# The last mixture of experts: each expert on its 160 places instead of on all tokens

### What is the reference?

```python
def _L3_ffn_ref(x, router_w, router_b, w1, b1, w2, b2):
    D_MODEL = 128
    D_HIDDEN = 512
    N_EXPERTS = 8
    TOP_K = 2
    CAPACITY_FACTOR = 1.25
    B, T, D = x.shape
    N = B * T
    E = N_EXPERTS
    capacity = max(1, math.ceil(N / E * CAPACITY_FACTOR))
    x_flat = x.reshape(N, D)
    logits = x_flat.astype(jnp.float32) @ router_w + router_b
    gates = jax.nn.softmax(logits, axis=-1)
    _, topk_idx = jax.lax.top_k(gates, TOP_K)
    expert_mask = jax.nn.one_hot(topk_idx, E, dtype=jnp.int32).sum(1)
    pos = jnp.cumsum(expert_mask, axis=0) - 1
    expert_mask = expert_mask * (pos < capacity)
    valid = expert_mask > 0
    pos_c = jnp.where(valid, pos, capacity)
    e_idx = jnp.broadcast_to(jnp.arange(E), (N, E))
    dispatched = x_flat[:, None, :] * valid[:, :, None].astype(x.dtype)
    buf = jnp.zeros((E, capacity + 1, D), x.dtype).at[e_idx.ravel(), pos_c.ravel()].add(dispatched.reshape(N * E, D))
    buf = buf[:, :capacity]
    h = jax.nn.gelu(jnp.einsum('ecd,edh->ech', buf, w1) + b1[:, None, :], approximate=False)
    out = jnp.einsum('ech,ehd->ecd', h, w2) + b2[:, None, :]
    pos_g = jnp.minimum(pos_c, capacity - 1)
    gathered = out[e_idx, pos_g]
    weights = (gates * valid).astype(x.dtype)
    y = jnp.einsum('ned,ne->nd', gathered, weights)
    return y.reshape(B, T, D)
...
    x = x + _L3_ffn_ref(_L3_cond2_ref(x, ...), ...)
```

### Which lines change?

The first expert stays dense (all 1024 tokens), beside the router. For the other seven, VectorE makes place matrices (1 where a token has a place, 0 elsewhere) out of each token's place number; a product of the token rows with a place matrix gathers an expert's 160 tokens as columns. Each expert is then computed on 160 columns. Its output rows come as 128 main places and 32 rest places; the rests of four experts are stacked on one set of 128 partitions. Products with transposed place matrices, which carry the gates, add the outputs to their tokens in PSUM over all seven experts. Place numbers and gates for these go through DRAM (`slots`) and are read back spread over the partitions (`pgb`). The transposes back, the sum into `X` and the store, in two halves, are now in the same stage. The router's small loads are sent in stage `l3t`; the ten filler products at the head of the stage are gone. The other user of the old function keeps its path with the parts for two experts cut out.

```diff
-def rows_to_columns(nc, name, src, dst_cols, ident):
+def rows_to_columns(nc, name, src, dst_cols, ident, early=None):
...
+        if early is not None:
+            @block.sync
+            def _(sp):
+                early(sp)
...
-def routed_mlps(nc, name, x_cols, I, router, w1, b1, w2, b2, func, top, capacity, c_scratch, dst, C, early=None):
+def routed_mlps(nc, name, x_cols, I, router, w1, b1, w2, b2, func, c_scratch, dst, C, early=None):
...
+def dispatched_mlps(nc, name, x_cols, x_rows, I, pre, loads, CAP, slots, y0, X, out, C):
+    w1, b1, w2, b2 = (I[pre + n] for n in ("w1", "b1", "w2", "b2"))
+    FCH = w1.shape[2] // P
+    STEPS = FCH * B
+    OVER = CAP - P
...
+        w1s = st.sb("w1", [P, E, FCH * P])
+        w2s = st.sb("w2", [P, E, FCH, D])
+        pg = st.sb("pg", [P, 2, NT, E])
+        pgb = st.sb("pgb", [P, E, 2, NT, P])
+        put = st.sb("put", [P, NT, E - 1, CAP])
+        taken = st.sb("taken", [P, E - 1, CAP])
+        inner = st.sb("inner", [P, 2, FCH, CAP])
+        o_main, o_rest = st.sb("o_main", [P, 2, D]), st.sb("o_rest", [P, 2, D])
+        rest = st.sb("rest", [P, 2, NT, P])
+        ps = st.ps("ps", [P, 8, N])
...
+        def group_of(e):
+            return (e - 1) // 3
+        def stack_of(e):
+            return (e - 1) // STACK, slice((e - 1) % STACK * OVER, (e - 1) % STACK * OVER + OVER)
+        @block.sync
+        def _(sp):
+            for e in range(E):
+                sp.dma_start(w1s[:, e, :], w1[e, :, :]).then_inc(w_in[e] if e else first_in, 16)
+                sp.dma_start(b1s[:, e, :], b1[e, :, :]).then_inc(w_in[e], 16)
+                sp.dma_start(w2s[:, e, :, :], w2[e, :, :].rearrange("(c p) n -> p c n", p=P)).then_inc(w_in[e], 16)
+                if e == 2:
+                    sp.dma_start(b2b[:, :, :], dram_view(b2, 0, [[0, P], [D, E], [1, D]])).then_inc(b2b_in, 16)
+            sp.wait_ge(turned_in, 1)
+            sp.dma_start(slots, pgT[:, :]).then_inc(stored, 16)
+            sp.wait_ge(stored, 16)
+            for e in range(E):
+                sp.dma_start(pgb[:, e, :, :, :], dram_view(slots, e * P, [[0, P], [E * P, 2 * NT], [1, P]]))\
+                    .then_inc(pg_in[e], 16)
+            for h in range(B):
+                sp.wait_ge(rows_ready, h + 1)
+                sp.dma_start(out[h * N:(h + 1) * N, :].rearrange("(t p) d -> p t d", p=P), X[:, h * TPB:(h + 1) * TPB, :])\
+                    .then_inc(out_in, 16)
+            sp.wait_ge(out_in, 32)
+        @block.tensor
+        def _(pe):
+            def up0(j):
+                f, h = j // B, j % B
+                if j >= 3:
+                    pe.wait_ge(h_in, j - 2)
+                pe.matmul(ps[:, j % 3, :], w1s[:, 0, f * P:(f + 1) * P], x_cols[:, h * N:(h + 1) * N], start=True,
+                          stop=True).then_inc(h_out, 1)
+            def down0(j):
+                f, h = j // B, j % B
+                pe.wait_ge(w_in[0], 32)
+                pe.wait_ge(h_in, j + 1)
+                last = pe.matmul(ps[:, 4 + h, :], w2s[:, 0, f, :], hid[:, j % 4, :], start=f == 0, stop=f == FCH - 1,
+                                 skip_group_check=True)
+                last.then_inc(y_out if f == FCH - 1 else downed, 1)
+            def take(g, t):
+                bank = 6 + g % 2
+                width = len(GROUPS[g]) * CAP
+                if t == 0 and g == 2:
+                    pe.wait_ge(taken_in, 1)
+                pe.wait_ge(put_ready, g * NT + t + 1)
+                last = pe.matmul(ps[:, bank, 0:width], x_rows[:, t, :], put[:, t, GROUPS[g][0] - 1:GROUPS[g][-1], :],
+                                 start=t == 0, stop=t == NT - 1)
+                if t == NT - 1:
+                    last.then_inc(group_out, 1)
+            def up(e):
+                pe.wait_ge(taken_in, group_of(e) + 1)
+                pe.wait_ge(w_in[e], 48)
+                if e > 1:
+                    pe.wait_ge(up_in, (e - 1) * FCH)
+                for f in range(FCH):
+                    at = f % 2 * (N // 2)
+                    last = pe.matmul(ps[:, f // 2, at:at + CAP], w1s[:, e, f * P:(f + 1) * P], taken[:, e - 1, :],
+                                     start=True, stop=True, skip_group_check=True)
+                    if f % 2 == 1:
+                        last.then_inc(up_out, 1)
+            def down(e):
+                k, rows = stack_of(e)
+                pe.wait_ge(up_in, e * FCH)
+                if e > 1:
+                    pe.wait_ge(main_in, e - 1)
+                if e > STACK:
+                    pe.wait_ge(rest_in, e - STACK)
+                for f in range(FCH):
+                    last = pe.matmul(ps[:, 2, 0:D], inner[:, e % 2, f, 0:P], w2s[:, e, f, :], start=f == 0,
+                                     stop=f == FCH - 1)
+                last.then_inc(main_out, 1)
+                for f in range(FCH):
+                    last = pe.matmul(ps[rows, 3, 0:D], inner[:, e % 2, f, P:CAP], w2s[:, e, f, :], start=f == 0,
+                                     stop=f == FCH - 1, skip_group_check=True, tile_position=(0, rows.start))
+                last.then_inc(rest_out, 1)
+            def back(e):
+                pe.wait_ge(main_in, e)
+                pe.wait_ge(back_ready, e)
+                if e == 1:
+                    pe.wait_ge(y_in, 2)
+                for h in range(B):
+                    last = pe.matmul(ps[:, 4 + h, :], o_main[:, e % 2, :],
+                                     pgb[:, e, 0, h * TPB:(h + 1) * TPB, :], start=e == 1, stop=False,
+                                     skip_group_check=True)
+                last.then_inc(back_done, 1)
+            def back_rest(k):
+                n = min(E - 1 - k * STACK, STACK)
+                pe.wait_ge(rest_in, k * STACK + n)
+                pe.wait_ge(rest_ready, k * STACK + n)
+                for h in range(B):
+                    last = pe.matmul(ps[:, 4 + h, :], o_rest[0:n * OVER, k, :],
+                                     rest[0:n * OVER, k, h * TPB:(h + 1) * TPB, :], start=False, stop=k == 1,
+                                     skip_group_check=True)
+                    if k == 1:
+                        last.then_inc(all_out, 1)
+            loads.wait(pe)
+            for h in range(B):
+                pe.matmul(ps[0:E, 3 + 4 * h, :], loads.router[:, :], x_cols[:, h * N:(h + 1) * N], start=True, stop=True)\
+                    .then_inc(lt_out, 1)
+            pe.transpose(ps[:, 6, 0:E], loads.b2s[:, :], C.ident[0:E, 0:E]).then_inc(b2_out, 1)
+            pe.wait_ge(first_in, 16)
+            up0(0)
+            pe.wait_ge(lt_in, 2)
+            for t in range(NT):
+                last = pe.transpose(L[:, t, :], lt[:, t * P:(t + 1) * P], C.ident[0:E, 0:E])
+            last.then_inc(logits, 1)
+            up0(1)
+            for j in range(2, STEPS):
+                if j == 6:
+                    pe.wait_ge(mask_ready, 1)
+                    pe.matmul(cnt, C.upto[:, :], oh2[:, :, :], start=True, stop=True)
+                    pe.matmul(tot, C.ones[:, :], oh2[:, :, :], start=True, stop=True).then_inc(counted, 1)
+                up0(j)
+                down0(j - 2)
+            down0(STEPS - 2)
+            down0(STEPS - 1)
+            for t in range(NT):
+                take(0, t)
+                if t == 4:
+                    pe.wait_ge(gates_ready, 1)
+                    pe.transpose(ps[:, 2, 0:P], pg[:, :, :, :].rearrange("p k t e -> p (k t e)"), C.ident[:, :])\
+                        .then_inc(turned, 1)
+            for t in range(NT):
+                take(1, t)
+            up(1)
+            for t in range(NT):
+                take(2, t)
+            for e in range(1, E):
+                if e + 1 < E:
+                    up(e + 1)
+                if e > 1:
+                    back(e - 1)
+                if e - 1 == STACK:
+                    back_rest(0)
+                down(e)
+            back(E - 1)
+            back_rest(1)
+            for h in range(B):
+                pe.wait_ge(cols_ready, h + 1)
+                for t in range(h * TPB, (h + 1) * TPB):
+                    last = pe.transpose(ps[:, h, t % TPB * P:(t % TPB + 1) * P], y0[:, t * P:(t + 1) * P], C.ident[:, :])
+                last.then_inc(rows_out, 1)
+        @block.scalar
+        def _(act):
+            load_table(act, st, ACT.Exp, x_cols[:, 0:1])
+            loads.wait(act)
+            act.wait_ge(lt_out, 2)
+            act.activation(lt[:, N:2 * N], ps[0:E, 7, :], ACT.Identity, bias=loads.bias[:, 0:1]).then_inc(lt_in, 1)
+            act.wait_ge(shifted, 1)
+            act.activation(s[:, :, :], s[:, :, :], ACT.Exp).then_inc(expd, 1)
+            load_table(act, st, ACT.Gelu, x_cols[:, 0:1])
+            act.wait_ge(w_in[0], 32)
+            for j in range(STEPS):
+                act.wait_ge(h_out, j + 1)
+                if j >= 4:
+                    act.wait_ge(downed, j - 3)
```

(213 more changed lines are left out.)

### What did one profiled run look like?

One profiled execution on the slowest core, in us unless ns is written; L12 is line 12 of the kernel. 1 busy time (PEld: TensorE's weight loads), 2 busy tenths in 40 slices (PEclk: granted clock), 3 DMA queues, 4 the chain that ended last, 5 costly groups with the idle time before them and its releaser, 6 DMA issues. The chain is left out here.

```text
span 2308.7 us, 33650 instructions
## 1 busy us (share of the span) xinstructions
PE 1969.1 (85%) x10772; PEld 1076.5 (47%) x10772; DVE 1210.5 (52%) x3367; ACT 984.4 (43%) x2474; POOL 687.7 (30%) x761
## 2 busy tenths in 40 slices
PE   3799879987998866899488889979898797799898
PEld 2455535544564333456245634435455453455543
DVE  4677547746755554674754641154435343777311
ACT  1466236625644221664223524334434342566233
POOL 0177100007843200873030021134223140376011
PEclk8799979998999997899798989989979988899999
DMA  2730020003300001320100014000000004300220
GB/s 52 183 68 1 5 75 1 1 12 108 92 21 2 18 4 36 101 70 1 29 9 11 2 34 133 1 6 2 15 10 6 16 8 84 103 2 1 73 76 10
DMA packets 86027, 85.56 MB, mean 37 GB/s; under 512 B 23314, under 2 KB 62898, under 8 KB 85874
## 3 DMA queue, kind: packets, MB, share of 16 engines
q1 hardware_dynamic: 85874, 83.70, 12.9%
HBM read 82.96 MB, written 16.42 MB: 43 GB/s over the span
## 5 line engine op out<-in xcount | busy, mean ns | idle before, releaser
L117 ACT ACT_TABLE_LOAD x40 | 51.3, 1283 | 228.4 <-PEq L90 228.3
L801 ACT ACTIVATE l0b_at_S<-l0b_at_S,l0b_at_nmax 128x513 f32<-128x513 f32 (+3 forms) x128 | 71.2, 557 | 54.3 <-DVE l0b_at_nmax L845 38.5
L801 ACT ACTIVATE l1b_at_S<-l1b_at_S,l1b_at_nmax 128x513 f32<-128x513 f32 (+3 forms) x128 | 71.1, 556 | 54.1 <-DVE l1b_at_nmax L845 39.4
L801 ACT ACTIVATE l0c_at_S<-l0c_at_S,l0c_at_nmax 128x513 f32<-128x513 f32 (+3 forms) x128 | 71.1, 556 | 46.3 <-DVE l0c_at_nmax L845 30.4
L801 ACT ACTIVATE l3b_at_S<-l3b_at_S,l3b_at_nmax 128x513 f32<-128x513 f32 (+3 forms) x128 | 71.1, 556 | 45.7 <-DVE l3b_at_nmax L845 32.1
L801 ACT ACTIVATE l0a_at_S<-l0a_at_S,l0a_at_nmax 128x512 f32<-128x512 f32 (+3 forms) x128 | 71.0, 555 | 43.7 <-DVE l0a_at_nmax L845 43.6
L845 DVE CUSTOM_DVE_ANT_0 l0b_at_S<-l0b_at_psS,l0b_at_S,l0b_nnull 128x512 f32<-128x512 f32 (+3 forms) x128 | 65.0, 546 | 45.3 <-PE l0b_at_psS L735 33.5
L845 DVE CUSTOM_DVE_ANT_0 l1b_at_S<-l1b_at_psS,l1b_at_S,l1b_nnull 128x512 f32<-128x512 f32 (+3 forms) x128 | 65.0, 546 | 45.1 <-PE l1b_at_psS L735 33.6
L677 POOL TENSOR_TENSOR l0b_at_S<-l0b_at_bias,mask_bk 128x1024 f32<-128x1024 f32 (+1 forms) x64 | 87.8, 1406 | 0.0
L677 POOL TENSOR_TENSOR l1b_at_S<-l1b_at_bias,mask_bk 128x1024 f32<-128x1024 f32 (+1 forms) x64 | 87.8, 1405 | 0.0
L677 POOL TENSOR_TENSOR l3b_at_S<-l3b_T,mask_bf 128x1024 f32<-128x1024 f32 (+1 forms) x64 | 87.7, 1405 | 0.0
(11 more groups left out here) (1133 smaller groups left out, 4909.5 us busy)
## 6 DMA issues: line engine op xcount, KB each, us to landing
bias_copies_l0c<-bias_table_l0c SPq DMA_DIRECT2D x1, 5112.0 KB, 27.3
bias_copies_l0a<-bias_table_l0a SPq DMA_DIRECT2D x1, 5112.0 KB, 29.0
bias_copies_l3b<-bias_table_l3b SPq DMA_DIRECT2D x1, 5112.0 KB, 28.8
l0c_T<-bias_copies_l0c SPq DMA_DIRECT2D x4, 1024.0 KB, 9.1
l0a_T<-bias_copies_l0a SPq DMA_DIRECT2D x4, 1024.0 KB, 8.5
l0b_at_bias<-in_fside_16xSxS SPq DMA_DIRECT2D x16, 256.0 KB, 3.7
l1b_at_bias<-in_fside_16xSxS SPq DMA_DIRECT2D x16, 256.0 KB, 3.8
l2f_w<-in_L_ffn_W SPq DMA_DIRECT2D x16, 256.0 KB, 4.2
```

Of the source, the lines that this page charges most:

```text
L117: act.activation(st.sb(f"table_{func.name}{n}", [P, 1])[:, :], x, func, scale=0.0)
L801: act.activation(x, x, ACT.Exp, bias=nmax[:, s % 2, qt, h:h + 1], scale=-1.0, accum_out=rsum[:, s % 2, qt, h:h + 1]).then_inc(probs, 1)
```

### What were the times without the change?

| what | us |
|---|---|
| median of three runs | 2311.59 |
| the profiled execution, its own time | 2310.52 |
| its span | 2308.7 |
| first instruction of stage `l3f` | 2176.4 |
| its first GELU | 2187.4 |
| its last instruction (VectorE) | 2301.0 |
| last instruction of `l3v` | 2304.0 |
| issue of the store | 2304.3 |

### What was predicted before the run?

TensorE was taken to bound the last expert stage, falling from 111 to about 68 us. Sum: 43 - 5 + 7 - 3, about 42 to 46 us less, giving 2267 us, range 2252 to 2286.

### Faster or slower?

Change in run time: -0.22%.

The median of 20 runs is 2305.82 us (2298.02 to 2309.75), against 2309.97 us (2308.56 to 2314.34) in 20 runs of the kernel before. The ratio is 0.9978, with a 95% interval of 0.9971 to 0.9985: faster by 0.2%, about 4 us where some 43 were forecast. The profiled execution, one of the shorter ones (2301.34 us), has a span of 2299.6 us (before 2308.7).

A forecast was written before the change was run, and what follows sets the result against it.

The forecast's parts named there:

- The step that failed: Last expert stage: weights returning through DRAM, 8 MB in 512-byte pieces, take 30 to 35 us; 4 to 6 us of stall.
- The rival: Way to slower: each broadcast takes twice 7.5 us, queued in series, 120 us from 2203, ending near 2335; slower 0.03.
- TensorE's part: Last expert stage: TensorE's work falls from 111 to about 68 us, with seven experts at 4.75 us each.
- bringing the tokens in: TensorE in the last expert stage: 16 products of 480 columns and eight of 160, 15 us.
- VectorE's work: Last expert stage: about 3.3 us an expert, fitting underneath TensorE's work.
- The head: Start of the last expert stage: earlier loads win 3 to 4 us, a slower clock loses 3 us.
- The loads sent a stage earlier: Before the last expert stage: sending loads one stage earlier wins 3 to 4 us.
- the slower clock without the filler products: Head of the last expert stage: without filler products the clock is slower, losing 3 us.
- The end: End of the kernel: two stage borders and half the last store saved, winning 3 us.

### Why was the prediction right in its work and wrong in its time?

**The cause.** The change took the work off TensorE as forecast, and gave nearly all of it back as a wait for eight loads that spread place numbers and gates over the partitions. They took 77.7 us (8.39 MB at 108 GB/s), and TensorE waited 33.2 us for VectorE, which was itself waiting for them. The loads were slow because the 16 rows of 512 bytes that each of them reads for every one of the 128 partitions lie 4096 bytes apart in DRAM. With 64 bytes of padding in each row of that table, so that the rows lie 4608 bytes apart, and nothing else altered, the kernel took 2264.9 us instead of 2305.8: 41 us, the gain that was missing.

**The step that failed** is "I allow 30 to 35, begun near 2203, about the pace of the experts, and 4 to 6 us of stall at the first ones". This prices the eight loads that spread place numbers and gates at 30 to 35 us, and what TensorE loses by them at 4 to 6. The loads did begin at 2201.7 us. They took 77.7 us, and TensorE's waits for VectorE, which makes of them the matrices that bring the outputs back to their tokens, summed to 33.2 us, 22.7 of them at the first expert. The estimate scaled the loads of the kernel before, 4 MB in about 11 us, by bytes, with something added for shorter pieces. It was about right for pieces of 512 bytes: with the pieces 4608 bytes apart the loads ran at 290 GB/s, so 8.39 MB take 29 us, and TensorE waited about 2 us in all. What it left out is where in DRAM the pieces lie; the loads before had read each row whole, 4 KB in one piece, and so said nothing about that.

**The rival was named but not weighed.** The prediction's way to a slower kernel was that the broadcasts take 15 us each in series, 120 us, ending near 2335 us. They did come one behind the other, 77.7 us for the eight, 9.7 each. Right in kind, too large in size, and chances of 3% for slower and 1% for the same time left hardly any room for the case between.

**TensorE's part holds.** With the loads reading 8 KB in one piece the chain is TensorE's without a gap while the seven experts run, and each term can be read: an expert 4.88 us (forecast 4.75), bringing the tokens in 15.2 us (2197.92 to 2214.17, less 1.1 for an expert's products in between; forecast 15), the rests 3.45 us (3.4). That kernel took 2263.6 us, with a padded table 2264.9; the forecast was 2267. That the two lie so close owes something to luck: with the padded table the stall was 2 us instead of 5, the head won more and the end less than forecast (below), and the differences cancel. VectorE's work of 3.1 us an expert (two matrices at 1.28, two evictions at 0.29) fits underneath, as forecast; the GELU of 160 columns, 0.4 us, too.

**The head** won more than forecast. The loads sent a stage earlier were to win 3 to 4 us and the slower clock without the filler products to lose 3. From the last copy into the columns to the first GELU it took 9.2 us (2173.80 to 2183.03), before 11.2 (2176.16 to 2187.36): 2.0 us won. The router's first product began 3.9 us sooner after that copy; its four instructions then ran at a granted clock of 0.50 and took 3.6 us, before at 0.82 and 2.3 us.

**The end** won almost nothing, where 3 us were forecast. From the last product to the last addition into `X` it takes about 2.2 us now and took 5.4 (2298.6 to 2304.0), since no stage lies between. But from that addition to the end of the span it takes 7.7 us (2291.9 to 2299.6), before 4.7 (2304.0 to 2308.7), although only half of `X` is still to be stored. The store is not what takes longer: its bytes have moved by 2294.0 us, 5.6 us before the end of the span, and before by 2307.2, 1.5 us before it. What fills the time behind it the profile doesn't show, and no run tried it.

**What stays open.** That the distance decides, for rows that all partitions share, is shown by padding alone; at 2048 bytes apart, another bad distance, the loads came at 142 GB/s and the kernel took 2284.2 us (one run), at 768 bytes 290 GB/s and 2266.6 us (one run). That sharing is needed is suggested: at 4096 bytes apart, with rows of each partition's own, the kernel took 2262.7 us, but those rows also lay in another and larger tensor. Which part of the memory is fought over is not shown. The Trainium skill, page "DMA: Bandwidth & Descriptors", section "Latency and other measured facts", has copies of 16 KiB rows that come at about half the rate at distances of 4 and 8 MiB in HBM, restored at 4 MiB by 4 KiB of padding but not by 192 bytes, and infers aliasing of memory channels, not verified. The traces here agree that a distance of a power of two can be slow and that padding cures it; they differ in size, since 4 KB already suffices and 512 bytes of padding between an expert's rows restore the rate.

### What carries over to other kernels?

A load that spreads a small table over the partitions is not priced by its bytes, nor by bytes and number of pieces: look at the distance in DRAM between the pieces that follow each other. Lay what one load reads side by side, so that each partition reads one long piece, or try rows padded off the power of two; here 64 bytes a row were worth 41 us. And where a change moves the limit from TensorE to a transfer, price that transfer with the pattern that it will have, not by scaling one of another pattern.

### What did the runs show of the hardware?

- Rows shared by all 128 partitions, in pieces of 512 bytes: 108 GB/s at 4096 bytes apart, 142 at 2048, 290 at 768 and at 4608. Own rows for each partition, in another and larger tensor: 290 GB/s at 4096 too.
- Pieces of 512 bytes were held to about 290 GB/s over whole stretches, pieces of 8 KB went at 400 to 440. The Trainium skill, page "DMA: Bandwidth & Descriptors", section "Specifications", gives 512 bytes as the smallest transfer for line rate; here they stayed at two thirds of the long pieces.
- While the loads were slow, the DMA engines were busy for only 0.5 to 0.6 of the time. A low busy share of DMA did not mean that DMA had time to spare.
- While TensorE had no work for 22.7 us its granted clock fell to 0.5 (1.2 GHz), and the first expert's four back instructions took 3.8 us, against 2.0 for the second expert's at 1.0. Here this cost nothing that shows: the next load was still on its way.
